# A decoder of two layers on one core: a new written-out order of every engine's steps, and rows in memory set 64 bytes apart

## The chip, the core and the metric
The kernel runs as one program on one core of a Trainium2 chip. The metric is the time of one execution in microseconds (us). Its five engines run programs of their own and meet only through semaphores: TensorE (PE: matmuls; PEld: their weight loads), VectorE (DVE), ScalarE (ACT), GpSimd (POOL) and SyncE (SP), which here only issues transfers.

## The reference
`x` is 32 sequences of 128 tokens with 128 channels; `ctx` has 256 channels. Each line adds to `x`:

```python
x = x + attn(layernorm(x))               # 16 heads of 8, grouped linear weights
x = x + xattn(ctx, layernorm(x), mask)   # 8 heads of 16
x = x + ffn(layernorm(x))                # 8 experts, 2 per token, one after the other; its own layernorm at the end
x = x + mamba(layernorm(x))              # convolution of 4 taps, 2 chunks of 64, 4 heads of 64, gate, rms norm
x = x + depool(layernorm(x), ctx, lens)  # rms norm, projection, a decaying scan over ctx, picked by position
x = x + lowrank(layernorm(x))            # 128 -> 32 -> 512, gelu, 512 -> 32 -> 128
```

## The kernel before
The 32 sequences are cut into 8 groups of 4 (`NG`, `G`; 512 tokens a group, one PSUM bank wide). Three stages follow each other.

**Stage A** is both attentions and the experts' gate. A group passes through seven lanes: Q (norm, q, k, v of attention 0), S (its 8 score pairs `s0` to `s7`, only for the row maxima), P (its scores again, transposed, exponentials and values; then `proj` and X1), K (keys and values from `ctx`), L (norm, query and maxima of attention 1), R (its exponentials, values and output, X2) and G (norm, gate, the ranks of the tokens, scatter to memory). Q splits q and k into three bf16 parts each (`parts`), stores them to `parts_out` in memory (L511, 1 KB a row), and loads them back as `terms_even` or `terms_odd` with six products of parts on 48 partitions (L517, four transfers of 384 KB a group). `s0` waits for those.

**The expert stage** gathers the tokens by expert; its order is a plain loop. **Stage C** has lanes L (norm 3 and X3, norm 4, convolution and the gate z, the time steps dt), M (the scan: per sequence one matmul with R (`seg`), an exponential, a product M, four matmuls (`y`); then Y, its squares and the output projection, X4), D (the scan over `ctx`: `tri`, `cu`, `OH`, `bnd`, `sel`) and N (norm 5, X5, norm 6, and the low-rank part: Pt, `v1`, gelu HF, `u2`, Qt, `v2`, X6, store).

What each engine does next is a written-out list. A lane is a generator with a fixed count of steps, each engine has its own version (many steps are empty on an engine), and `follow` takes them in the order of a list of (lane, group). `ordered` makes the list by sorting: step k of lane X of group g stands at g times the period plus the k-th number in X's row. These numbers are no waits; only their sorted order counts. Before, one list served all engines of a stage. Each engine runs strictly in its order, and waits on semaphores where an input is not there: so a step that waits holds up all that stands behind it on that engine. `s_pair` (two banks) takes each pair of score blocks until DVE has their maxima (`mx0` to `mx7`, L1247), so `s1` waits for `mx0`, and so on; `p_pair` does the same between the second scores (L1834, L1929) and ACT's exponential (L1002).

Lines of the two kernels differ by up to 23; the lines named below are those of before.

Of the kernel before, what the change touches and what calls it, by code (L numbers as in the profile page):

```python
# [29 lines left out]
NT = 6  # L30
H0, D0 = 16, 8
# [56 lines left out]
ORDER_A = ordered(T_A, {  # L88
# [39 lines left out]
T_C = 34.0  # L128
ORDER_C = ordered(T_C, {
    "L": [-11.05, -7.06, -3.07, -1.53, 4.04, 5.05, 6.31, 10.82, 15.53, 15.77, 17.59, 19.39, 19.88],  # L130
    "M": [20.92, 21.07, 22.68, 25.4, 28.71, 30.57, 30.87, 31.41, 34.97, 37.22],
    "D": [21.41, 27.09, 29.6, 38.75],
    "N": [39.28, 49.53, 51.37, 53.23, 56.62, 57.25, 63.95, 65.18, 74.26, 80.3, 121.14],
})

# [4 lines left out]
def build(nc, x, ctx_t, ctx_in, mask, m_t, l_t, w_in, w_p, w_r, w_conv, w_experts, w_v1, w_v2, out):  # L140
# [11 lines left out]
    with everything:  # L152
# [330 lines left out]
        def _(sp):  # L483
# [9 lines left out]
            def q_lane(g):  # L493
# [147 lines left out]
            load_f(0)  # L641
            follow(ORDER_C, {"L": l_lane, "M": m_lane, "D": d_lane, "N": n_lane})
            sp.wait_ge(stored, 16 * NG)

        @block.gpsimd
        def _(pool):
# [182 lines left out]

            follow(ORDER_A, {"Q": q_lane, "S": s_lane, "P": p_lane, "K": k_lane, "L": l_lane, "R": r_lane, "G": g_lane})  # L830

# [118 lines left out]

            follow(ORDER_C, {"L": l_lane, "M": m_lane, "D": d_lane, "N": n_lane})

        @block.scalar
        def _(act):
# [256 lines left out]

            follow(ORDER_C, {"L": l_lane, "M": m_lane, "D": d_lane, "N": n_lane})

        @block.vector
        def _(dve):
# [1075 lines left out]
```

## Time and profile before

| | |
|---|---|
| median of 3 runs | 1155.48 us (1153.07 to 1155.78) |
| the profiled execution | 1158.17 us, of which the span shown is 1156.4 us |
| busy, share of the span | PE 75%, PEld 49%, DVE 54%, ACT 40%, POOL 35% |
| mean granted TensorE clock | 0.821 of 2.4 GHz |
| stage A, experts, stage C | until about 560 us, until about 707 us, until the end |

A busy share of 75% says only that PE is the engine to look at; what a new order can change is where PE waits, and that is read per stage and per period (one group enters a stage and one leaves it, 8 times over).

### The profile page before, as it was taken

To read this page: it belongs to the slowest core of one execution; us is meant where nothing else is said; L and a number is where in the kernel's file an instruction comes from. 1 tells how busy PE (TensorE), PEld (TensorE's weight loads), DVE (VectorE), ACT (ScalarE), POOL (GpSimd) and SP (SyncE) were. 2 spreads that over 40 slices of the span, in tenths; PEclk is the share of its full clock that TensorE was granted. 3 is DMA by queue.
4 is the path that set the end of the run, shared out by engine and by line. 5 is a ranking of instruction groups with operands and counts; after the bars stand their busy time and mean duration, and the time that the engine had idled before them with its cause. 6 is when DMAs were issued, how large, how long until landed. Compare 5 with 4: busy or idle time off the path is not lost.

```text
span 1156.4 us, 20795 instructions
## 1 busy us (share of the span) xinstructions
PE 867.4 (75%) x7280; PEld 565.4 (49%) x7280; DVE 620.0 (54%) x1935; ACT 461.0 (40%) x905; POOL 408.2 (35%) x534
## 2 busy tenths in 40 slices
PE   2365998989898989865187682787978888787875
PEld 1123565656564656554076571353644545364442
DVE  1325576777777666442778373347364653736441
ACT  2032334444344424211054352446555454654531
POOL 4783031505051313221268584223233231423310
PEclk8577989999999969866599796777878888787875
DMA  6512140413131300200443341000010110000000
GB/s 215 151 46 102 51 134 26 136 51 111 47 103 56 93 6 7 66 10 1 131 127 103 109 139 40 0 28 28 1 37 1 37 37 1 29 1 28 9 10 10
DMA packets 56087, 66.98 MB, mean 58 GB/s; under 512 B 8302, under 2 KB 48499, under 8 KB 54192
## 3 DMA queue, kind: packets, MB, share of 16 engines
q1 hardware_dynamic: 51392, 55.35, 16.1%
q0 software_dynamic: 4592, 10.30, 2.6%
q8 instruction: 60, 0.98, 0.4%
q14 instruction: 43, 0.35, 0.1%
HBM read 40.59 MB, written 26.55 MB: 58 GB/s over the span
## 4 chain that ended last, share of the span: by engine, by line
PE 57%; DVE 16%; issue 9%; POOL 7%; ACT 6%; DMA 4%; SPq 1%; POOLq 0%; ACTq 0%; DVEq 0%
PE banks L2043 5%; PE banks L1755 5%; PE banks L1758 4%; PE banks L1803 4%; PE banks L1834 3%; PE banks L2090 3%; DVE mx L1247 3%; PE banks L2108 3%; PE banks L2112 2%; POOL slots L882 2%; PE banks L1903 2%; PE banks L1736 2%; DVE AT L1269 2%; PE banks L1926 2%; POOL fused L882 2%
## 5 line engine op out<-in xcount | busy, mean ns | idle before, releaser
L731 POOL TENSOR_TENSOR norm_rstd<-norm_ve,halfneg 128x4 f32<-128x4 f32 x56 | 57.1, 1019 | 378.0 <-DVE norm_ve L1242 327.3
L1002 ACT ACTIVATE PT<-banks 128x1024 f32<-128x1024 f32 x96 | 98.2, 1023 | 206.1 <-PE banks L1834 133.0
L1247 DVE TENSOR_REDUCE mx<-banks 128x8 f32<-128x1024 f32 x96 | 117.4, 1223 | 107.5 <-PE banks L1803 69.9
L1269 DVE RECIPROCAL AT<-banks 128x256 f32<-128x256 f32 x32 | 53.8, 1724 | 44.2 <-PE banks L1758 44.2
L1736 PE MATMUL banks<-ident,norm_xn 128*128 128x128 f32 x160 | 33.4, 347 | 47.5 <-ACT norm_xn L961 47.5
L961 ACT ACTIVATE norm_xn<-X,norm_shift,norm_rstd 128x128 f32<-128x128 f32 x128 | 52.4, 481 | 39.6 <-POOL norm_shift L733 39.6
L1755 PE MATMUL banks<-PT,V 128*32 128x128 f32 x1536 | 59.7, 304 | 0.0
L2043 PE MATMUL banks<-YNT,wconv 128*128 128x512 f32 x128 | 58.2, 599 | 0.0
L750 POOL TENSOR_TENSOR xb<-Xin,WR 128x512 f32<-128x512 f32 x8 | 10.1, 1262 | 135.5 <-DVE X L1317 135.5
L1755 PEld LDWEIGHTS banks<-PT,V 128*32 128x32 f32 x1536 | 45.8, 122 | 24.4 <-issue 22.9
L2017 PE MATMUL banks<-W,HS 128*128 x320 | 46.2, 288 | 15.3 <-issue 13.5
L1087 ACT ACTIVATE HS<-banks,wt 128x128 f32<-128x128 f32 x160 | 45.6, 368 | 26.3 <-PE banks L2003 26.3
L1926 PE MATMUL banks<-QT,KT 32*128 32x128 f32 x512 | 45.3, 326 | 13.2 <-ACT PT L1002 12.5
L1758 PE MATMUL banks<-PT,block 128*32 128x512 f32 x384 | 54.9, 648 | 0.0
L1736 PEld LDWEIGHTS banks<-ident,norm_xn 128*128 128x128 f32 x160 | 24.4, 181 | 62.4 <-issue 53.4
L1803 PE MATMUL banks<-terms_even 48*128 48x128 bf16 x512 | 28.6, 239 | 33.8 <-DVE mx L1247 15.2
L1926 PEld LDWEIGHTS banks<-QT,KT 32*128 32x128 f32 x512 | 38.1, 223 | 25.3 <-ACT PT L1002 19.0
L2017 PEld LDWEIGHTS banks<-W,HS 128*128 128x128 f32 x320 | 39.1, 192 | 22.1 <-issue 21.6
L2090 PE MATMUL banks<-R,after 128*128 128x512 f32 x64 | 47.7, 838 | 0.8 <-ACT EX L1148 0.8
L908 POOL TENSOR_TENSOR R<-tri,dA 128x512 f32<-128x512 f32 x32 | 33.5, 1046 | 37.5 <-DVE dA L1589 25.2
L1803 PEld LDWEIGHTS banks<-terms_even 48*128 48x128 bf16 x512 | 16.2, 102 | 61.9 <-DVE mx L1247 21.2
L2003 PE MATMUL banks<-xgT,wt 128*128 128x128 f32 x320 | 45.8, 290 | 0.5 <-issue 0.4
(297 smaller groups left out, 2062.3 us busy)
## 6 DMA issues: line engine op xcount, KB each, us to landing
parts_out<-parts SPq DMA_DIRECT2D x16, 384.0 KB, 2.6
terms_even<-parts_out SPq DMA_DIRECT2D x16, 384.0 KB
terms_odd<-parts_out SPq DMA_DIRECT2D x16, 384.0 KB
xg<-slots SPq DMA_DIRECT2D x40, 129.0 KB
CT<-in_ctx_t SPq DMA_DIRECT2D x8, 512.0 KB, 5.1
parts_out<-parts SPq DMA_DIRECT2D x16, 256.0 KB, 2.2
C<-in_ctx SPq DMA_DIRECT2D x8, 512.0 KB, 4.0
xg<-slots SPq DMA_DIRECT2D x40, 66.0 KB
```

Of the source, the lines that this page charges most:

```text
L731: pg.tensor_tensor(N.rstd[:], N.ve[:], halfneg[:, 0:G], ALU.pow).then_inc(pool_link, 1)
L1002: ac.activation(PT[:, at // 2 % NPT, 2 * (k % 2):2 * (k % 2) + 2, :].rearrange("p j n -> p (j n)"), p_pair, ACT.Exp, scale=scale).then_inc ...
L1247: v.tensor_reduce(mx[:, :, heads].rearrange("p b h -> p h b"), s_pair.rearrange("p (h b c) -> p h b c", h=2, b=G), AX.X, ALU.max).then_inc ...
L1269: v.reciprocal(AT[:, half], heads_sum[:, half]).then_inc(vec_link, 1)
L1736: ins = nc.tensor.transpose(dst[:, cols(b)], src[:, b, 0:D], ident[:])
L1755: mm(heads_out[32 * j:32 * j + 32, cols(b)], V[:, b, j, at * i:at * i + 32], pt[:, j, cols(b)], start=i == 0 and b == 0, stop=last and b = ...
L1758: ins = mm(heads_sum[32 * j:32 * j + 32, :], ones[:, at - width * i:at - width * i + 32], pt[:, j, :], start=i == 0, stop=last, skip_group ...
L1803: ins = mm(dst[:, cols(b)], first[rows, c, cols(b)], second[rows, c, cols(b)], start=b == 0, stop=closed, skip_group_check=True)
L1926: mm(dst[:, cols(b)], KT[g % 2][strip, i, cols(b)], QT[strip, cols(b)], start=b == 0, stop=False, skip_group_check=True)
L2017: ins = mm(bank[4 + Q % 2][:, cols(k)], HS[:, Q % 2, k, c, :], w("w2")[:, bass.ds(at_expert[k] + 128 * c, 128)], start=c == 0, stop=c == E ...
L2043: ins = mm(dst, wconv[:, i, a:a + n], YNT[:, :, i:i + S], start=i == 0, stop=i == TAPS - 1)
L2090: mm(bank[2][:, :], after[:], R[:, t % 2].rearrange("u h t -> u (h t)"), start=True, stop=True).then_inc(seg_psum, 1)
```

## The change
Three things. (1) All numbers of both tables are new, and each engine now sorts its own list: `SHIFTS_A` is empty, so in stage A all lists still agree, while `SHIFTS_C` moves some 30 steps on single engines in stage C. (2) With stage C's lane L now a group further ahead, VectorE gets one new wait, before X3 of group g, for X4 of group g-2, which stands ahead of it on the same engine. (3) The rows of `parts_out` lie 1088 bytes apart instead of 1024, so that the eight rows that make one partition of the terms are no longer one piece of 8 KB but eight of 1 KB. No operation is added or left out.

```diff
-def ordered(period, lanes, moved={}):
+def ordered(period, lanes, moved={}, shifts={}):
...
-            steps += [(at + t, rank, k, name, g) for k, t in enumerate(times)]
+            steps += [(at + t + shifts.get((name, k), 0.0), rank, k, name, g) for k, t in enumerate(times)]
...
-    "K": [-5.47, 17.51, 43.74, 47.15],
+    "K": [1.03, 14.35, 44.79, 45.92],
...
+ORDER_A = {e: ordered(T_A, TIMES_A, {("Q", 1): -16.5}, d) for e, d in SHIFTS_A.items()}
...
-    "L": [-11.05, -7.06, -3.07, -1.53, 4.04, 5.05, 6.31, 10.82, 15.53, 15.77, 17.59, 19.39, 19.88],
+    "L": [-44.31, -29.33, -25.5, -10.35, -0.74, 5.53, 9.55, 10.39, 11.49, 12.82, 19.33, 19.27, 24.83],
...
-    parts_out = nc.dram_tensor("parts_out", (2, 2, NT, 128, GT), BF16).ap()
+    parts_out = nc.dram_tensor("parts_out", (2, 2, NT, 128, GT + 32), BF16).ap()[:, :, :, :, 0:GT]
...
-                    src = out_g[operand].rearrange("k (a d c) n -> a k d (c n)", a=2, d=D0)
+                    src = out_g[operand].rearrange("k (a d c) n -> a k d c n", a=2, d=D0)
                     for a in range(2):
-                        sp.dma_start([QP, KP][operand][g % 2][64 * a:64 * a + NT * D0].rearrange("p c n -> p (c n)"), src[a]
+                        sp.dma_start([QP, KP][operand][g % 2][64 * a:64 * a + NT * D0], src[a]
...
+                if g >= 2:
+                    dve.wait_ge(x4_ready, g - 1)
                 v.tensor_tensor(X3[g % 2][:], tg[:], X2b[:, G * g:G * g + G, :], ALU.add).then_inc(x3_ready, 1)
```

**Place 1: TensorE in stage A, where group 3's maxima begin.** Before (names: `oh` is the gate's choice, whose ranks are L1969 to L1974; `terms_odd` alone is `s0` of group 3; `mp1` is the turning of attention 1's maxima, `nm1`; `CT0` is lane K's key matmul; `NM0,SEL0` with `terms_even` is a second score of group 2, and `PT,V0_0` the values behind it):

```order
L1834 MATMUL banks<-NM0,SEL0 128x512 x2
L1969 MATMUL banks<-oh,tri_bf 128x64
L1971 MATMUL banks<-oh,ones_bf 128x48
L1971 MATMUL banks<-oh,ones_bf 128x32
L1971 MATMUL banks<-oh,ones_bf 128x16
L1974 MATMUL banks<-oh,ones_bf 128x16 x4
L1803 MATMUL banks<-terms_odd 128x128 x8
L1743 MATMUL banks<-ident_bf,mp1 100x128 x4
L1866 MATMUL banks<-CT0,W 128x512 x2
```

The same place on TensorE now:

```order
L1889 MATMUL banks<-CT0,W 128x512 x2
L1992 MATMUL banks<-oh,tri_bf 128x64
L1994 MATMUL banks<-oh,ones_bf 128x48
L1994 MATMUL banks<-oh,ones_bf 128x32
L1994 MATMUL banks<-oh,ones_bf 128x16
L1997 MATMUL banks<-oh,ones_bf 128x16 x4
L1826 MATMUL banks<-terms_odd 128x128 x8
L1826 MATMUL banks<-terms_even 128x128 x8
L1857 MATMUL banks<-NM0,SEL0 128x512 x2
L1778 MATMUL banks<-PT,V0_0 32x128 x16
L1781 MATMUL banks<-PT,block0 32x512 x4
L1826 MATMUL banks<-terms_odd 128x128 x8
```

The key matmul has moved ahead of the ranks, and `nm1`, which came right after `s0`, now comes after `s1` (it is the next row), with a second score and its values in between. In the same way `nm0` of the next group, which was followed by a second score and then the query `q1`, is now followed by `q1` first; `q,k` stand ahead of the last values of P; the gate stands after a pair of values and not before. On DVE lane K's `negrow` and KT now stand ahead of `mx0`, and lane G's `pos` between `mx0` and `mx1`.

**Place 2: TensorE in stage C, lane M of group 1.** Before (`norm6_xn` turned, then `R,after` is `seg`, `M,xdt` is `y`, `cu` and `OH` are lane D, `YNT6,W` is `u1`, `Pt,V1w` is `v1`, `ones_f` the squares of Yz):

```order
L2121 MATMUL banks<-lf,tri 128x4
L2090 MATMUL banks<-R,after 128x512
L1736 MATMUL banks<-ident,norm6_xn 128x128 x4
L2090 MATMUL banks<-R,after 128x512
L2100 MATMUL banks<-M,xdt 64x128 x4
L2124 MATMUL banks<-cu,decay 128x512
L2090 MATMUL banks<-R,after 128x512
L2100 MATMUL banks<-M,xdt 64x128 x4
L2129 MATMUL banks<-ones_c,OH 128x1 x4
L2162 MATMUL banks<-YNT6,W 128x512
```

The same stretch on TensorE now, from its `seg3` on:

```order
L2113 MATMUL banks<-R,after 128x512
L2123 MATMUL banks<-M,xdt 64x128 x8
L2193 MATMUL banks<-Pt,V1w 128x512 x4
L2147 MATMUL banks<-cu,decay 128x512
L2152 MATMUL banks<-ones_c,OH 128x1 x4
L2198 MATMUL banks<-terms_even,W 32x512 x4
L2131 MATMUL banks<-ones_f,terms_even 128x1 x8
L2135 MATMUL banks<-woutn,Yz 128x128 x8
```

`tri` has moved from ahead of `seg0` to behind the first `y`, `cu` and `OH` to behind `v1`, and `u2` (`terms_even,W`), which came after the output and the turning of norm 4, now comes before the squares.

**Place 3: VectorE in stage C, the same lane.** Before (`bi`, `bw` and `OH` follow `cu` in lane D; `M` is the product that `y` waits for):

```order
L1612 TENSOR_TENSOR M<-EX,Gm 128x512
L1654 SCALAR_TENSOR_TENSOR cu<-C,cr,gb 128x128 x4
L1658 TENSOR_SCALAR bi<-banks 128x4
L1659 TENSOR_SCALAR bw<-bi 128x4
L1660 TENSOR_TENSOR bi<-bi,bw 128x4
L1662 TENSOR_SCALAR OH<-iota_row,bi 128x128 x4
L1612 TENSOR_TENSOR M<-EX,Gm 128x512
```

The same place on VectorE now:

```order
L1635 TENSOR_TENSOR M<-EX,Gm 128x512 x2
L1677 SCALAR_TENSOR_TENSOR cu<-C,cr,gb 128x128 x4
L1681 TENSOR_SCALAR bi<-banks 128x4
L1682 TENSOR_SCALAR bw<-bi 128x4
L1683 TENSOR_TENSOR bi<-bi,bw 128x4
L1685 TENSOR_SCALAR OH<-iota_row,bi 128x128 x4
L1635 TENSOR_TENSOR M<-EX,Gm 128x512 x2
```

Two products M now stand ahead of lane D's block instead of one; further on, `sel` stands ahead of X4 instead of behind it.

## Rows read from the trace of the kernel before

**Rows 1.** The page: shares of the chain that ended last, by engine
```profile
PE 57%; DVE 16%; issue 9%; POOL 7%; ACT 6%; DMA 4%; SPq 1%; POOLq 0%; ACTq 0%; DVEq 0%
```

**Rows 2.** Windows: stretch, length, busy us of each engine, clock, DMA share, GB/s
```profile
314.00:369.00 55.00, 48.89 (x638) 31.69 (x638) 40.01 (x107) 23.40 (x36) 17.94 (x21) 0.97 0.29 86
871.00:922.00 51.00, 41.15 (x199) 25.17 (x199) 27.06 (x96) 27.44 (x53) 14.99 (x18) 0.83 0.07 22
```

**Rows 3.** Waits of PE, 150 to 480 us: total us, times, longest
```profile
PE banks L1743 <- DVE run L1431: 10.5, 6, 2.0
PE banks L1803 <- DVE mx L1247: 8.7, 11, 1.4
PE banks L1926 <- ACT PT L1002: 7.8, 13, 1.1
PE banks L1803 <- ACT NM L1010: 6.9, 6, 1.2
```

**Rows 4.** Timeline of PE, one period of stage A: start, us, instructions, idle before
```profile
328.28 0.40 PE L1803 MATMUL banks<-terms_odd 48*128 48x128 bf16 x8 [1.16 <-ACT NM L1010]
...
351.43 0.43 PE L1743 MATMUL banks<-ident_bf,mp 128*100 128x128 bf16 x4 [1.69 <-DVE run L1431]
...
358.04 0.40 PE L1803 MATMUL banks<-terms_even 48*128 48x128 bf16 x8 [1.35 <-DVE mx L1247]
```

**Rows 5.** Chain that ended last: the same step in two neighbouring periods
```profile
310.89 3.36 DVE AT L1269 x2
...
364.46 3.36 DVE AT L1269 x2
```

**Rows 6.** Timeline of PE: the first group's projection
```profile
97.53 1.44 PE L1849 MATMUL banks<-W,AT 128*128 128x128 f32 x8 [3.02 <-DVE AT L1273]
```

**Rows 7.** Waits of PE, 772 to 1072 us
```profile
PE banks L2121 <- DVE lf L1647: 31.5, 6, 5.3
...
PE banks L2108 <- ACT terms_even L1156: 7.8, 6, 1.3
```

**Rows 8.** Timeline of PE, one period of stage C
```profile
871.14 1.95 PE L2049 MATMUL banks<-YNT,wconv 128*64 128x256 f32 x16
...
892.28 0.59 PE L2121 MATMUL banks<-lf,tri 128*128 128x4 f32 x2 [5.26 <-DVE lf L1647]
...
911.24 3.67 PE L2108 MATMUL banks<-ones_f,terms_even 128*128 128x1 f32 x16 [1.30 <-ACT terms_even L1156]
...
919.74 1.57 PE L2175 MATMUL banks<-terms_even,W 128*32 128x512 f32 x8
...
922.22 1.95 PE L2049 MATMUL banks<-YNT,wconv 128*64 128x256 f32 x16
```

**Rows 9.** Timeline of DVE in the same period
```profile
896.72 1.91 DVE L1654 SCALAR_TENSOR_TENSOR cu<-C,cr,gb 128x128 f32<-128x128 f32 x4
...
899.13 1.89 DVE L1662 TENSOR_SCALAR OH<-iota_row,bi 128x128 bf16<-128x128 f32 x4
```

**Rows 10.** Timeline of POOL in the same period
```profile
890.31 1.04 POOL L908 TENSOR_TENSOR R<-tri,dA 128x512 f32<-128x512 f32 x1 [0.32 <-DVE dA L1589]
```

**Rows 11.** Windows: two us inside the squares of stage C
```profile
912.00:914.00 2.00, 2.00 (x11) 2.00 (x11) 0.00 (x0) 2.00 (x5) 0.00 (x0) 0.50 0.03 8
```

**Rows 12.** Transfers, 26 to 28 us: packets, MB, share of 16 engines
```profile
q1 hardware_dynamic: 28, 0.23, 36.3%
```

**Rows 13.** Transfers, 21 to 23 us: packets, MB, share of 16 engines
```profile
q1 hardware_dynamic: 704, 0.69, 99.4%
```

**Rows 14.** Timelines of SP and PE: issue of the terms' loads and `s0`, groups 0 and 6
```profile
24.04 3.14 SPq L517 DMA_DIRECT2D terms_even<-parts_out  x4
...
43.18 0.61 PE L1803 MATMUL banks<-terms_even 48*128 48x128 bf16 x8 [9.99 <-DMA terms_even<-parts_out]
...
320.78 3.01 SPq L517 DMA_DIRECT2D terms_even<-parts_out  x4
...
349.34 0.40 PE L1803 MATMUL banks<-terms_even 48*128 48x128 bf16 x8
```

More of the change, by code:

```diff
@@ L82, in ordered @@
             at = g * period + moved.get((name, g), 0.0)
-            steps += [(at + t, rank, k, name, g) for k, t in enumerate(times)]
+            steps += [(at + t + shifts.get((name, k), 0.0), rank, k, name, g) for k, t in enumerate(times)]
     return [(name, g) for _, _, _, name, g in sorted(steps)]
 T_A = 50.0
-ORDER_A = ordered(T_A, {
[8 rows of a table removed]
+SHIFTS_A = {
+    "SP": {},
+    "POOL": {},
+    "ACT": {},
+    "DVE": {},
+    "PE": {},
+}
+TIMES_A = {
[7 rows of a table added]
+}
+ORDER_A = {e: ordered(T_A, TIMES_A, {("Q", 1): -16.5}, d) for e, d in SHIFTS_A.items()}
 def first_units(order, lanes):
@@ L109, in first_units @@
     return at
-MAX_AT = first_units(ORDER_A, {"S": (0, 7), "L": (4, 7)})
-EXP_AT = first_units(ORDER_A, {"P": (0, 7), "R": (0, 3)})
-ATT_AT = first_units(ORDER_A, {"P": (12, 12), "R": (8, 8)})
+MAX_AT = first_units(ORDER_A["PE"], {"S": (0, 7), "L": (4, 7)})
+EXP_AT = first_units(ORDER_A["PE"], {"P": (0, 7), "R": (0, 3)})
+ATT_AT = first_units(ORDER_A["PE"], {"P": (12, 12), "R": (8, 8)})
 def follow(order, lanes):
@@ L128 @@
 T_C = 34.0
-ORDER_C = ordered(T_C, {
-    "L": [-11.05, -7.06, -3.07, -1.53, 4.04, 5.05, 6.31, 10.82, 15.53, 15.77, 17.59, 19.39, 19.88],
[L131 to L134, printed above, removed]
+SHIFTS_C = {
+    "SP": {("L", 11): 1.14, ("M", 5): -3.6, ("M", 6): -3.93},
+    "POOL": {("L", 10): -5.72, ("M", 7): 6.22},
+    "ACT": {("D", 3): -7.12, ("L", 10): -4.66, ("L", 12): -2.32, ("M", 2): 2.35, ("M", 4): 0.81, ("M", 7): 2.51,
+           ("N", 4): 1.28},
+    "DVE": {("L", 3): -4.26, ("L", 10): -4.16, ("L", 12): -3.86, ("M", 0): 1.04, ("M", 1): 0.45, ("M", 7): 2.01,
+           ("N", 6): 4.11, ("N", 7): 3.53},
+    "PE": {("D", 0): 1.63, ("D", 1): 1.51, ("D", 3): -5.12, ("L", 9): 2.9, ("L", 11): 1.21, ("M", 3): 0.91,
+           ("M", 7): 4.56, ("N", 5): -1.61, ("N", 8): -2.53, ("N", 9): -2.05},
+}
+TIMES_C = {
+    "L": [-44.31, -29.33, -25.5, -10.35, -0.74, 5.53, 9.55, 10.39, 11.49, 12.82, 19.33, 19.27, 24.83],
+    "M": [20.67, 21.31, 21.91, 24.29, 26.37, 30.52, 30.99, 30.49, 38.73, 42.33],
+    "D": [23.68, 30.33, 32.57, 41.36],
+    "N": [42.77, 46.59, 48.03, 53.61, 56.72, 60.69, 62.32, 65.04, 69.68, 78.43, 85.77],
+}
+ORDER_C = {e: ordered(T_C, TIMES_C, {}, d) for e, d in SHIFTS_C.items()}
 N_VALUES, N_CONST, N_EXPERT, N_LATE, N_VEC = 6, 34, 14, 5, 5
@@ L641, in _ @@
             load_f(0)
-            follow(ORDER_C, {"L": l_lane, "M": m_lane, "D": d_lane, "N": n_lane})
+            follow(ORDER_C["SP"], {"L": l_lane, "M": m_lane, "D": d_lane, "N": n_lane})
             sp.wait_ge(stored, 16 * NG)
@@ L828, in g_lane @@
                 yield
[L830 removed]
+            follow(ORDER_A["POOL"], {"Q": q_lane, "S": s_lane, "P": p_lane, "K": k_lane, "L": l_lane, "R": r_lane, "G": g_lane})
             pool.wait_ge(tail_ready, 1)
@@ L949, in n_lane @@
                     yield
-            follow(ORDER_C, {"L": l_lane, "M": m_lane, "D": d_lane, "N": n_lane})
+            follow(ORDER_C["POOL"], {"L": l_lane, "M": m_lane, "D": d_lane, "N": n_lane})
         @block.scalar
@@ L1066, in g_lane @@
                 yield
-            follow(ORDER_A, {"Q": q_lane, "S": s_lane, "P": p_lane, "K": k_lane, "L": l_lane, "R": r_lane, "G": g_lane})
+            follow(ORDER_A["ACT"], {"Q": q_lane, "S": s_lane, "P": p_lane, "K": k_lane, "L": l_lane, "R": r_lane, "G": g_lane})
             for r in range(2):
@@ L1210, in n_lane @@
                 yield
-            follow(ORDER_C, {"L": l_lane, "M": m_lane, "D": d_lane, "N": n_lane})
+            follow(ORDER_C["ACT"], {"L": l_lane, "M": m_lane, "D": d_lane, "N": n_lane})
         @block.vector
@@ L1440, in g_lane @@
                 yield
-            follow(ORDER_A, {"Q": q_lane, "S": s_lane, "P": p_lane, "K": k_lane, "L": l_lane, "R": r_lane, "G": g_lane})
+            follow(ORDER_A["DVE"], {"Q": q_lane, "S": s_lane, "P": p_lane, "K": k_lane, "L": l_lane, "R": r_lane, "G": g_lane})
             dve.wait_ge(const_pool, N_CONST + N_EXPERT - 1)
@@ L1724, in n_lane @@
                 yield
-            follow(ORDER_C, {"L": l_lane, "M": m_lane, "D": d_lane, "N": n_lane})
+            follow(ORDER_C["DVE"], {"L": l_lane, "M": m_lane, "D": d_lane, "N": n_lane})
         @block.tensor
@@ L1979, in g_lane @@
                 yield
-            follow(ORDER_A, {"Q": q_lane, "S": s_lane, "P": p_lane, "K": k_lane, "L": l_lane, "R": r_lane, "G": g_lane})
+            follow(ORDER_A["PE"], {"Q": q_lane, "S": s_lane, "P": p_lane, "K": k_lane, "L": l_lane, "R": r_lane, "G": g_lane})
             at_expert = [None] * 4
@@ L2188, in _ @@
             pe.wait_ge(late_loaded, 48)
-            follow(ORDER_C, {"L": l_lane, "M": m_lane, "D": d_lane, "N": n_lane})
+            follow(ORDER_C["PE"], {"L": l_lane, "M": m_lane, "D": d_lane, "N": n_lane})
 def layout(i):
```

2 lines of the change are left out of this document (1 added, 1 removed), and 13 rows, old and new, of tables (ORDER_A, TIMES_A).

## The prediction
> **What bounds the kernel now.** I read the shares of the chain first: TensorE holds 57% of it and no other engine more than 16% [rows 1], so a gain must come from TensorE's program. Then the windows by stage: in stage A TensorE is busy 48.9 of 55 us at a clock of 0.97; in stage C 41.2 of 51 us at 0.83 [rows 2]. So stage A leaves about 6 us idle in a period, and stage C about 10 us and a third of its time at the lower of the two clock levels. The expert stage has a loop of its own that the edit doesn't touch. Its 147 us stay.
>
> Next, who is waited for in stage A. Four waits come to 33.9 us in 330 us, six periods: 5.65 us each [rows 3]. A period is the distance of the same step in the chain, 364.46 - 310.89 = 53.57 us [rows 5]; about 48 us of it is TensorE work. In stage C there are two large waits, for DVE's `lf` and ACT's squares [rows 7]; a period there is 922.22 - 871.14 = 51.1 us [rows 8].
>
> **Stage A, step by step.** A wait goes when other ready work stands between the two ends of it.
> - `nm1` waits 1.69 us [rows 4] for DVE's `pos` block of the gate, which itself needs the ranks. Now `s0`, a second score, a pair of values and `s1` stand between the ranks and `nm1`, some 4 us of work. DVE meanwhile must do KT, `mx0` and `pos`, and I find `nm1` free by the time it is reached. Minus 1.7 us.
> - The first second score of a group waits 1.16 us for ACT's copy of the turned maxima [rows 4]. Now `q1`, 1 us of matmuls, stands in between; it waits some 0.2 us for its own copy. Minus 1.0.
> - `s2` waits 1.35 us for `mx1` [rows 4]. Now `nm1` and a turning (0.9 us) stand between `s1` and `s2`, but `pos` (1.4 us of DVE) stands between `mx0` and `mx1`. I take 0.7 us as left. Minus 0.65.
> - In lane R the exponentials are waited for, 1.3 us a period (7.8 in six [rows 3]), and the other waits for maxima and for the attention's quotient. Spreading `st1` to `st3` between Q's and S's matmuls leaves about 0.35 us of 1.55. Minus 1.2.
> - What is late next: `s7` now stands between two pairs of values, where `mx6` is still queued on DVE behind X1, `mx5` and the statistics. It waits about 1 us. Plus 1.0.
>
> Together minus 3.55 us a period, and with six such periods minus 21.3. The period would be 50.0 us with 2.2 us of idle. The lower bound of the gain is the first wait alone, the one with the widest cover: 10.5 us [rows 3]. The upper bound is all four waits, 33.9 us. The first group's projection waits 3.02 us [rows 6], because DVE does Q's `rest` ahead of the quotient and `rest` needs `q,k`, which came after the values. Now `q,k` come first, and the quotient follows the values at once. That shifts about 1 us. Stage A: minus 22.
>
> **Stage C, step by step.** Lane M of a group starts when its turnings end (887.0 us in the period of [rows 8]). TensorE then stood 5.26 us, until `lf` let `tri` go, and `seg0` came behind it. `lf` isn't what `seg0` needs: that is R, ready at 890.31 + 1.04 = 891.35 us [rows 10]. With `tri` behind the first `y`, `seg0` starts at about 891.4 us instead of 892.7, 1.3 us earlier. Then DVE sets the pace: two M, then `cu` (1.91) and `OH` (1.89) with 0.5 us between [rows 9], then the other two. This makes `y2` wait some 1.5 us, where before `y` and `cu` were waited for in smaller portions. `v1` follows at 904.0 us instead of 906.3, then `cu`'s matmul, `OH` and `u2`, and the squares begin at about 910.4 us instead of 911.24 [rows 8]: ACT's squares are ready then, so the 1.30 us wait is gone. So lane M is 0.8 us shorter although `u2` is in it, and the stretch from the output to the next turnings is shorter by `u2`, which was 1.4 us of it (1.57 with its tail [rows 8]). Minus 2.2 us a period. Six periods give 13.2, the last group 0.8, since there `u2` isn't on the path. Against it: X3 of group 1 is now made ahead of group 0's dt, plus 0.8 us at the entry, and `sel` ahead of X4 delays the last group's tail by about 0.7. Stage C: minus 12.5. The new wait on X4 costs nothing: X4 of two groups before is ahead of it on DVE itself, by a whole period, and if it weren't, X3 would be late, which has some 2.5 us until it delays norm 5. Bounds for stage C: 5 us (only the earlier `seg0`, and only half the time) and 25 us (below).
>
> **The loads in pieces of 1 KB.** A piece of 8 KB took 0.363 x 16 x 2 / 28 = 0.415 us [rows 12], on six of the engines (36.3% is 5.8 of 16). A piece of 1 KB, here in stores, took 0.994 x 16 x 2 / 704 = 0.0452 us [rows 13], eight of them 0.361 us. Nothing in the change makes it more than six engines. A group's 192 pieces are 32 to an engine: 13.3 us now, 11.6 us at the rate of the small ones. Only group 0's loads are on the path (issued at 24.04, `s0` waits until 43.18 [rows 14]); no row shows a load in pieces of this size, so I take zero, with 1.7 us to either side. In the other groups loads end about 337 us where `s0` starts at 349.34 [rows 14]: 12 us of cover, some 10 in the shorter period. [...]
>
> **Sum.** Minus 22 - 12.5 + 0 = minus 34.5 us against the profiled execution's 1158.2 us: 1123.7. The median of the runs is 2.7 us below that execution, so 1121. I say 1122.
>
> **Rivals.**
> - *Half of it comes back.* DVE and ACT run strictly in order, and each gain above rests on slacks of 0.5 us (`mx0` before `s1`, the copy before the first second score). If each is missed by that much, stage A gives 11 us and stage C 6: 1138. For it: DVE is already busy 40 of 55 us [rows 2]. Against: the largest wait has 4 us of cover. 0.23, from 1132 to 1151.
> - *The clock.* The squares and the output take 7.3 us at 0.50 [rows 11]. Before them TensorE now has less idle time, with `cu`'s matmul and `u2` ahead of them. At 2.4 GHz they would take at most half: 3.6 us in seven groups, 25 us more, 1097. [...] Against: the matmuls ahead are narrow ones, and the clock fell here behind `v1` already. The opposite can happen too, one more slow stretch over `v1` and `u2`, some 4 us a period; then stage C gives nothing, 1137, which lies in the rival above. 0.10.
> - *The waits only change their names.* Each removed wait is paid at the next step (`s7`, `y2`): 1152 to 1159. 0.07.
> - *Slower: the terms come late.* If a load piece of 1 KB costs p, a group takes 256 p. From p = 91 ns on (23.3 us) each group's `s0` waits, and at 103 ns the lateness of seven groups and the first has eaten the 34.5 us. At 113 ns the time is 1177. [...] Against: the stores at 45 ns. 0.08.
>
> **Chances and range.** Forecast 0.52 (1104 to 1132), half 0.23, clock 0.10, same 0.07, slower 0.08. A measurement of this kernel tells about 0.3%, 3.5 us, from no change. So faster 0.85, same 0.07, slower 0.08. The range from 1104 to 1151 takes the forecast and the first rival and leaves out the rest.
>
> **What the new profile would show.** Period of stage A about 50 us, no wait of `nm1` for `pos`, a new one of `s7` for the maxima near 1 us. Stage C: `seg0` waits 4.4 us and `tri` nothing, no wait of the squares, a period of 48.9 us. The first `s0` near 43 us, and the loads' pieces near 46 ns. The prediction is wrong if DVE's share between `mx0` and `mx2` turns out to be the pace of stage A, or if TensorE's clock in stage C moves from 0.83 either way.

## The result, and the profile after

The changed kernel takes 1097.57 us (median of 4 runs, 1093.59 to 1104.1) against 1155.63 us: a ratio of 0.9504, 95% interval 0.9452 to 0.9555. The forecast was 1122, its range ended at 1104. The profiled execution took 1096.17 us, 62.0 less than the one before, where the sum had 34.5.

The first place to look is the page: the engine busy line of the kernel before, and of the changed one.

```profile
PE 867.4 (75%) x7280; PEld 565.4 (49%) x7280; DVE 620.0 (54%) x1935; ACT 461.0 (40%) x905; POOL 408.2 (35%) x534
```
```profile
span 1094.4 us, 20795 instructions
...
PE 834.1 (76%) x7280; PEld 538.4 (49%) x7280; DVE 612.0 (56%) x1935; ACT 462.1 (42%) x905; POOL 408.1 (37%) x534
...
PE 51%; DVE 16%; issue 13%; POOL 10%; ACT 5%; DMA 4%; SPq 1%; POOLq 0%; DVEq 0%; ACTq 0%
```

The same 7280 matmuls took 33.3 us less, at a mean granted clock of 0.849 (before 0.821). The rest of the 62 us, 28.7, is idle time of TensorE (1156.4 - 867.4 = 289.0 before, 1094.4 - 834.1 = 260.3 after). All terms of my sum were idle time; that the same work would be done at a higher granted clock was in it with zero.

**Stage A.** Windows from one `q1` to the next: of the kernel before two of the four periods of full work, the one behind them and the sum over six; then the changed kernel, where the fourth period is as the first (length, busy us of each engine, clock, DMA share, GB/s).

```profile
164.36:219.71 55.35, 49.51 (x624) 31.32 (x623) 38.76 (x104) 22.38 (x35) 16.03 (x20) 0.94 0.24 77
219.71:273.84 54.13, 47.87 (x624) 30.88 (x622) 38.62 (x104) 22.38 (x35) 18.58 (x23) 0.97 0.28 86
...
383.13:441.18 58.05, 51.83 (x607) 33.08 (x606) 38.12 (x91) 17.59 (x25) 14.73 (x17) 0.82 0.12 34
...
sum 325.63, PE 290.12 PEld 185.51 DVE 215.53 ACT 124.22 POOL 95.33; mean PE 48.35 PEld 30.92 DVE 35.92 ACT 20.70 POOL 15.89
```
```profile
161.12:211.22 50.10, 46.23 (x622) 29.99 (x623) 38.45 (x104) 22.50 (x35) 16.11 (x19) 1.00 0.31 87
211.22:262.95 51.73, 47.86 (x622) 30.75 (x623) 38.50 (x104) 22.61 (x35) 17.95 (x22) 0.97 0.30 87
262.95:316.24 53.29, 49.42 (x622) 31.47 (x623) 38.49 (x104) 22.61 (x35) 17.92 (x21) 0.94 0.35 86
...
366.34:413.74 47.40, 43.18 (x607) 27.84 (x607) 34.63 (x91) 17.92 (x25) 13.20 (x16) 1.00 0.19 50
...
sum 295.17, PE 272.76 PEld 175.97 DVE 212.93 ACT 125.48 POOL 95.66; mean PE 45.46 PEld 29.33 DVE 35.49 ACT 20.91 POOL 15.94
```

Length minus busy is 5.84 and 6.26 us before, and 3.87 in each full period after. But the same 46.2 us of work takes 47.9 at a mean clock of 0.97 and 49.4 at 0.94. Over six periods the stage gave 30.5 us, of which 13.1 are idle time (35.5 to 22.4) and 17.4 are clock (290.1 to 272.8), half of that in the period of 58.05 us alone.

The remaining waits, from the timeline of TensorE over one period after; these rows answer to [rows 4].

```profile
342.99 0.43 PE L1766 MATMUL banks<-ident_bf,mp 128*100 128x128 bf16 x4 [0.45 <-DVE run L1452]
...
344.79 0.40 PE L1826 MATMUL banks<-terms_even 48*128 48x128 bf16 x8 [0.93 <-DVE mx L1268]
...
353.47 1.16 PE L1949 MATMUL banks<-QT,KT 32*128 32x128 f32 x16 [0.22 <-ACT PT L1023]
...
356.85 0.40 PE L1826 MATMUL banks<-terms_even 48*128 48x128 bf16 x8 [0.26 <-DVE mx L1268]
...
362.19 0.40 PE L1826 MATMUL banks<-terms_even 48*128 48x128 bf16 x8 [1.11 <-DVE mx L1268]
...
365.23 0.40 PE L1766 MATMUL banks<-ident_bf,mp 128*96 128x128 bf16 x4 [0.19 <-DVE mp L1280]
366.34 1.10 PE L1910 MATMUL banks<-XT,W 128*128 128x512 f32 x2 [0.72 <-ACT XT L1058]
```

They are `nm1`, `s2`, an exponential, `s5`, `s7`, `nm0` and `q1`: 3.88 us.

**Stage C.** The same windows from one product for `dt` to the next. Before, the sum over six; after, a period of each kind and the sum.

```profile
sum 300.88, PE 246.16 PEld 150.64 DVE 157.56 ACT 164.86 POOL 91.11; mean PE 41.03 PEld 25.11 DVE 26.26 ACT 27.48 POOL 15.18
```
```profile
874.74:919.83 45.09, 38.17 (x200) 21.75 (x199) 25.87 (x96) 27.43 (x54) 15.17 (x18) 0.89 0.09 24
919.83:969.80 49.97, 42.69 (x199) 25.56 (x198) 26.43 (x96) 27.42 (x54) 15.17 (x18) 0.80 0.06 17
...
sum 279.73, PE 238.29 PEld 138.32 DVE 153.87 ACT 162.82 POOL 88.19; mean PE 39.72 PEld 23.05 DVE 25.64 ACT 27.14 POOL 14.70
```

21.15 us in six periods: 13.3 idle (54.7 to 41.4), 7.9 clock. Four of the six periods take 45 us and two take 50, with the same idle time (6.9 and 7.3). What differs is seen in the timeline of TensorE, a fast group and then a slow one; it answers to [rows 8].

```profile
894.98 2.07 PE L2113 MATMUL banks<-R,after 128*128 128x512 f32 x2 [4.37 <-POOL R L929]
...
910.13 2.07 PE L2147 MATMUL banks<-cu,decay 128*128 128x512 f32 x2
...
912.21 1.52 PE L2198 MATMUL banks<-terms_even,W 128*32 128x512 f32 x8
913.66 1.95 PE L2131 MATMUL banks<-ones_f,terms_even 128*128 128x1 f32 x16
915.47 2.03 PE L2135 MATMUL banks<-woutn,Yz 128*128 128x128 f32 x16
...
959.87 3.58 PE L2131 MATMUL banks<-ones_f,terms_even 128*128 128x1 f32 x16
963.31 3.76 PE L2135 MATMUL banks<-woutn,Yz 128*128 128x128 f32 x16
```

The first R is waited for 4.37 us, and the squares for nothing. Squares and output take 4.0 us at full clock (4.0 to 4.2 in the five fast groups; the clock is 1.00 from 914 to 916 us) and 7.3 at half (0.50 from 961 to 963 us). `cu`'s matmul stands at 0.50 in the fast group (910.13 to 912.20 us). Before, squares and output took 7.15 to 7.5 us in all eight groups; beside [rows 8, 11] these are the matmul of `cu`, at a clock of 1.00 (898.7 to 899.7 us), and the output of the same period, at 0.50 (915 to 918 us):

```profile
898.68 1.13 PE L2124 MATMUL banks<-cu,decay 128*128 128x512 f32 x2 [0.77 <-DVE cu L1654]
...
914.76 3.76 PE L2112 MATMUL banks<-woutn,Yz 128*128 128x128 f32 x16
```

**The loads.** The transfers from 26 to 30 us, where only the loads run; this answers to [rows 12].

```profile
q1 hardware_dynamic: 399, 0.40, 39.9%
```

The issue of group 0's loads on SP, and the first score on TensorE (timelines; [rows 14]):

```profile
23.80 7.28 SPq L538 DMA_DIRECT2D terms_even<-parts_out  x4
```
```profile
45.15 0.61 PE L1826 MATMUL banks<-terms_even 48*128 48x128 bf16 x8 [12.34 <-DMA terms_even<-parts_out]
```

A piece of 1 KB took 0.399 x 16 x 4 / 399 = 0.064 us, and group 0's first score came 2.0 us later. Not all of this is the pieces' price. Run e1 below has the same loads beside the old orders (0.374 x 16 x 4 / 384 = 0.062 us a piece), and there the score was only 0.6 us late; e2, with the new orders and the old loads, had it at 42.57 us. The loads' share of the 16 engines' time was 36.3% before [rows 12], 37.4% in e1 and 39.9% here, which is 5.8, 6.0 and 6.4 of 16; the trace doesn't name the engines.

```profile
43.79 0.61 PE L1803 MATMUL banks<-terms_even 48*128 48x128 bf16 x8 [10.83 <-DMA terms_even<-parts_out]
```

### The profile page after: what moved, and what is told of

Its sections match the earlier page's. It is cut to its first block, busy times and chain, and to the rows that moved or that the text cites. A ratio compares the mean times of both kernels' runs of the same rounds, so it can differ in the third digit from the quotient of the medians.

```text
span 1094.4 us, 20795 instructions
## 1 busy us (share of the span) xinstructions
PE 834.1 (76%) x7280; PEld 538.4 (49%) x7280; DVE 612.0 (56%) x1935; ACT 462.1 (42%) x905; POOL 408.1 (37%) x534
## 3 DMA queue, kind: packets, MB, share of 16 engines
q1 hardware_dynamic: 62144, 55.35, 17.8%
## 4 chain that ended last, share of the span: by engine, by line
PE 51%; DVE 16%; issue 13%; POOL 10%; ACT 5%; DMA 4%; SPq 1%; POOLq 0%; DVEq 0%; ACTq 0%
PE banks L2066 5%; PE banks L1778 3%; PE banks L2113 3%; DVE mx L1268 3%; PE banks L1826 3%; PE banks L1949 3%; PE banks L1781 3%; PE banks L1857 3%; PE banks L1926 3%; PE banks L2193 2%; POOL slots L903 2%; POOL fused L903 2%; PE banks L1759 2%; PE banks L2135 2%; PE banks L2131 2%
## 5 line engine op out<-in xcount | busy, mean ns | idle before, releaser
L2113 PE MATMUL banks<-R,after 128*128 128x512 f32 x64 | 48.9, 856 | 36.8 <-POOL R L929 35.7
L1759 PE MATMUL banks<-ident,norm_xn 128*128 128x128 f32 x160 | 31.2, 330 | 56.4 <-ACT norm_xn L982 56.4
L1759 PEld LDWEIGHTS banks<-ident,norm_xn 128*128 128x128 f32 x160 | 23.0, 171 | 75.4 <-issue 52.7
L1778 PE MATMUL banks<-PT,V 128*32 128x128 f32 x1536 | 53.6, 282 | 0.0
L1781 PE MATMUL banks<-PT,block 128*32 128x512 f32 x384 | 51.0, 603 | 0.0
L939 POOL TENSOR_TENSOR yr<-yse,halfneg 128x4 f32<-128x4 f32 x8 | 8.1, 1006 | 113.4 <-DVE yse L1653 113.4
L1949 PE MATMUL banks<-QT,KT 32*128 32x128 f32 x512 | 42.0, 308 | 8.2 <-ACT PT L1023 6.9
L1778 PEld LDWEIGHTS banks<-PT,V 128*32 128x32 f32 x1536 | 40.3, 112 | 15.9 <-issue 13.5
L2026 PE MATMUL banks<-xgT,wt 128*128 128x128 f32 x320 | 46.2, 291 | 0.4 <-issue 0.4
L1949 PEld LDWEIGHTS banks<-QT,KT 32*128 32x128 f32 x512 | 35.2, 208 | 20.6 <-ACT PT L1023 12.6
L2016 PE MATMUL banks<-ident,xg 128*128 128x128 f32 x80 | 17.0, 298 | 36.8 <-DMA xg<-slots 25.3
```

Of the source, the lines that this page charges most:

```text
L1759: ins = nc.tensor.transpose(dst[:, cols(b)], src[:, b, 0:D], ident[:])
L1778: mm(heads_out[32 * j:32 * j + 32, cols(b)], V[:, b, j, at * i:at * i + 32], pt[:, j, cols(b)], start=i == 0 and b == 0, stop=last and b = ...
L1781: ins = mm(heads_sum[32 * j:32 * j + 32, :], ones[:, at - width * i:at - width * i + 32], pt[:, j, :], start=i == 0, stop=last, skip_group ...
L1949: mm(dst[:, cols(b)], KT[g % 2][strip, i, cols(b)], QT[strip, cols(b)], start=b == 0, stop=False, skip_group_check=True)
L2113: mm(bank[2][:, :], after[:], R[:, t % 2].rearrange("u h t -> u (h t)"), start=True, stop=True).then_inc(seg_psum, 1)
```

## Experiments

### Which part brings what

Four kernels: the pitch and the pieces alone, the orders alone, and the order of one stage alone (the latter three without the new pitch).

```
# e1: before, plus
+    parts_out = ... (2, 2, NT, 128, GT + 32), BF16).ap()[:, :, :, :, 0:GT]
+    src = out_g[operand].rearrange("k (a d c) n -> a k d c n", a=2, d=D0)
# e2: after, minus these two lines
# e3: e2 with the old times of stage C, no SHIFTS_C, no wait on x4_ready
# e4: e2 with the old times of stage A
```

> The kernel before with the rows at a pitch of 1088 B and the loads in pieces of 1 KB, both old orders kept. In the profile of the changed kernel such a piece took about 68 ns beside other traffic, and the first score of group 0 came 2.0 us later. If that is the price of this part: 1157 to 1158 us, plus 2. If the pieces help (11.6 us for a group instead of 13.3, as for the small stores): 1154. If they were late in every group: over 1165.

> The changed kernel with the old pitch of 1024 B and loads in pieces of 8 KB. If the pieces of 1 KB cost 2 us at group 0 and are hidden otherwise: 1095 to 1096 us. If they matter in the new, shorter periods too, more than that comes back: below 1092.

> Only the new order of stage A; old order of stage C, no wait on X4, old pitch. Two theories. By the waits alone (idle time of TensorE fell by some 14 us between the stages' profiles, my forecast said 22): 1134 to 1141 us with the clock between 150 and 450 us at 0.92 as before. By waits and clock (the idle gaps that remain are too small to let the granted clock fall, so that the 17 us of busy time come too): 1121 to 1126 us, with the clock there at 0.97 or more and stage C's clock as before.

> Only the new order of stage C with its shifts and its wait on X4; old order of stage A, old pitch. By the waits alone (my forecast: 12.5 us; the profiles give 16): 1139 to 1143 us. With the clock of the squares and the output at full in most groups, as in the changed kernel: 1124 to 1128 us. Its sum with the A part tells whether the two are independent: together they should give 60 us.

Measured: e1 1158.2 us, ratio 1.0006 (0.9985 to 1.0028). e2 1094.2 us, 0.9466 (0.9433 to 0.9498). e3 1128.8 us, 0.9739 (0.9710 to 0.9767). e4 1127.7 us, 0.9736 (0.9701 to 0.9771). e4 lies where I expected it if the clock comes along (1124 to 1128), e3 between its two ranges (1121 to 1126 with the clock, 1134 to 1141 without). So the orders are the whole gain; stage A gives 28.7 us, stage C 29.8, and their sum, 58.5, is near the 63 of both together. The pieces of 1 KB cost 0.7 us by e1 and 4.4 by e2 beside the changed kernel; neither is told from nothing. Window 150 to 450 us of e3: TensorE's clock is 0.97, before 0.92.

### Does the clock bring time without a moved step?

I filled gaps with products of 128x128 in float32 that nothing reads. First e5 (changed kernel, 32 a group ahead of the first R), e6 (kernel before, 36 ahead of `lf`) and e7 (kernel before, 12 ahead of `nm1`), then the same with about half as many, since such a product turned out to be two passes of some 0.12 us:

```
# e5, e6, f1 (16, no new pitch), f2 (18): in m_lane behind the products of G
+                if g >= 1:
+                    for _ in range(32):
+                        mm(bank[5][:, 0:128], after[:], after[:], start=True, stop=True)
# e7, f3 (6): in l_lane ahead of nm1
+                    for _ in range(12):
+                        mm(one[:, 0:128], ident[:], ident[:], start=True, stop=True)
```

> The changed kernel with 32 products more a group in stage C (groups 1 to 7), of 128x128 float32, whose result nothing reads, put where TensorE stands 4.37 us for the first R. At the full clock such a product takes 0.115 us in a row, so they fill 3.7 us and delay nothing. Theory 1: the low clock behind that gap (6.8 us in each group) and at v1 to u2 (3.4 to 13.7 us) comes from TensorE having stood; filled, the gap lets the clock stay up, and 5 us a group of low clock on working TensorE go: a period of 41 to 43 us, 1065 to 1080 us in all. Theory 2: the clock has nothing to do with the gap: 1098 us, or some us more if the fillers run at the low clock and push the first R's product back.

> The kernel before, orders untouched, with 36 such products a group (groups 1 to 7) where it stands 5.26 us for lf: 4.1 us of filling. If the clock alone, without a single moved step, brings time in stage C (theory 1): the squares and the output go at 2.4 GHz as in the changed kernel or the 6.8 us stretch behind the gap goes, 3 to 5 us a period, 1120 to 1137 us. If the order is what counts and the clock only follows it (theory 2): 1157 us.

> The kernel before with 12 such products a group in stage A (groups 1 to 7), where TensorE stands 1.69 us for pos: 1.4 us of filling, no step moved, no wait shorter. Stage A has a low stretch of 3.4 us right behind this gap in every second period (from 296.2 us) and one behind the next cluster of gaps (from 320.1 us). Theory 1: the first kind goes, 3 of them, 1.6 us each: 1152 us; if the second kind goes with it, 1145 us. Theory 2: 1157 us.

Measured: e5 1106.2 us (0.9502, 0.9434 to 0.9570), e6 1163.4 us (1.0034, 0.9993 to 1.0076), e7 1162.9 us (1.0033, 0.9989 to 1.0077). The filling ran some 3 us too long in stage C and 1.1 in stage A, so these three tell little: in e6 a delay of 3 us a group cost 3 to 4 us in all.

> The changed kernel with 8 KB loads (as the run with the orders alone) and 16 filling products a group in the gap ahead of stage C's first R. A product of this kind is two passes of 0.115 us, which the run with 32 showed: 7.3 us were filled there instead of 3.7. Now 3.7 us are filled and nothing is pushed back. Theory 1 (the clock is what TensorE's standing makes it): the low stretches of 6.8 us behind the gap go and those in v1 to the output are rarer; periods of 41 to 43 us instead of 45 to 50, 1070 to 1082 us, a ratio of 0.925 to 0.935 to the kernel before. Theory 2 (the order alone counts): 1094 us as without the filling, 0.946.

> The kernel before with 18 such products a group in its gap ahead of lf, 4.1 of 5.26 us, no step moved or pushed back. With 36 the products ran 8.3 us and pushed the lane back by 3.1 us, and the time rose by 3 us only, while the 6.8 us low stretch behind the gap was gone. Theory 1: now the gain of that is left: 2 to 3 us a period, 1136 to 1146 us. If the low stretch in the squares goes as well, 1120 us. Theory 2: 1157 us.

> The kernel before with 6 filling products a group in stage A's gap ahead of nm1: 1.4 of 1.69 us, no step moved or pushed back. With 12 they ran 2.8 us, 1.1 us too long, in seven groups; the time rose by 3 to 5 us. Theory 1: the low stretches right behind this gap go, one in every second period, 3 of 1.6 us: 1149 to 1153 us. Theory 2: 1157 us.

Measured: f1 1110.4 us (0.9591, 0.9540 to 0.9643), f2 1153.8 us (0.9960, 0.9931 to 0.9988), f3 1155.6 us (0.9989, 0.9955 to 1.0023). My theory 1, a filled gap gives the clock and the clock gives time, fell: f2 has 4.6 us where it promised 10 to 20, and f1 is some 14 us slower than e2 (0.9591 to 0.9466). In f2 the clock did rise, to 0.90 to 0.93 in three of four periods (0.79 to 0.83 before), but these periods still took 49.2 to 49.8 us. The timeline of TensorE in f1 shows why, and POOL's below it:

```profile
897.41 3.84 PE L2105 MATMUL banks<-after 128*128 128x128 f32 x32
901.86 1.12 PE L2116 MATMUL banks<-R,after 128*128 128x512 f32 x2 [0.61 <-POOL R L929]
...
908.43 1.13 PE L2116 MATMUL banks<-R,after 128*128 128x512 f32 x2 [2.51 <-POOL R L929]
...
922.02 3.58 PE L2134 MATMUL banks<-ones_f,terms_even 128*128 128x1 f32 x16
```
```profile
900.77 2.04 POOL L929 TENSOR_TENSOR R<-tri,dA 128x512 f32<-128x512 f32 x2 [0.32 <-DVE dA L1612]
902.76 1.02 POOL L752 TENSOR_TENSOR norm_rstd<-norm_ve,halfneg 128x4 f32<-128x4 f32 x1
...
905.76 1.34 POOL L752 TENSOR_TENSOR norm_rstd<-norm_ve,halfneg 128x4 f32<-128x4 f32 x1
...
907.34 2.04 POOL L929 TENSOR_TENSOR R<-tri,dA 128x512 f32<-128x512 f32 x2
```

The first R's product ran at full clock (1.12 us at 1.00; 2.07 at 0.50 in the changed kernel), but the third R was made no sooner, since two norms and `cr` stand ahead of it on POOL. TensorE waited for it 2.51 us. The gap had only moved, closer to the squares, and these took 3.58 us at 0.50. So two more kernels: POOL's third and fourth R ahead of the norms, with the filling (g1) and without (g2).

```
 # e2's shifts of stage C
-    "POOL": {("L", 10): -5.72, ("M", 7): 6.22},
+    "POOL": {("L", 10): -5.72, ("M", 7): 6.22, ("D", 0): 1.3, ("L", 3): 4.0, ("L", 0): 4.0},
```

> The run with the filled gap (16 products, 8 KB loads), and on POOL the third and fourth R ahead of the roots for norm 4 and norm 3. Without this move the filled gap gave the clock back in lane M, but TensorE then stood 2.51 us for the third R, in front of v1 and the squares, and these ran at the low clock in most groups: 1110 us. Theory 3 (the clock pays only where TensorE is the pace, and a gap moves to where the next engine is the pace): without the wait for R lane M is 1.5 to 2.5 us shorter than with it, 1085 to 1100 us. If DVE's M then is waited for by as much: 1105 to 1110 us. Theory 1 in its plain form (filling always pays): below 1085 us.

> The same move on POOL without any filling, against 1094 us (the orders alone). In the fast groups the third R is not waited for, since seg0 and seg1 run at the low clock and take as long as POOL does. Theory 3: little, 1090 to 1096 us. If an earlier R lets lane M end earlier all the same: 1080 to 1088 us.

Measured: g1 1082.3 us (0.9351, 0.9307 to 0.9395), faster than both kernels and 1.2% faster than e2, which has the same loads; g2 1097.6 us (0.9469, 0.9433 to 0.9504), as e2. The two edits pay only together. Each lies just outside the range of theory 3, g1 on the fast side and g2 on the slow one. A window of g1:

```profile
863.23:904.84 41.61, 38.16 (x232) 24.17 (x231) 25.62 (x96) 27.34 (x54) 15.99 (x18) 1.00 0.09 26
```

41.6 us at a clock of 1.00, in which 3.8 us of the 38.16 busy ones are filling.

Last, the kernel before with only the two gaps right ahead of the squares filled, where TensorE is the pace behind them:

```
# g4: in v1 ahead of the wait for the third HF; and ahead of the squares' wait
+                        for _ in range(3):
+                            mm(bank[7][:, 0:128], after[:], after[:], start=True, stop=True)
+                for _ in range(5):
+                    mm(bank[2][:, 0:128], after[:], after[:], start=True, stop=True)
```

> The kernel before, no step moved, with 3 filling products where v1 stands 0.77 us for HF and 5 where the squares stand 1.30 us for ACT: 1.84 of 2.07 us, the two gaps just ahead of the stretch at 0.50. Here TensorE is the pace behind them. If it is those gaps that make the squares and the output slow: 3.5 us a period in seven groups, 1128 to 1135 us. If the clock falls for what lies further back (the waits for M and cu, the 5.26 us gap): 1156 us.

Measured: 1141.9 us (0.9836, 0.9803 to 0.9870), 17.8 us less with no step moved and eight products a group added. The timeline of TensorE in a group where it worked:

```profile
851.73 1.38 PE L2105 MATMUL banks<-after 128*128 128x128 f32 x10
853.12 2.24 PE L2110 MATMUL banks<-ones_f,terms_even 128*128 128x1 f32 x16
855.22 2.03 PE L2114 MATMUL banks<-woutn,Yz 128*128 128x128 f32 x16
```

From the second group on the squares took 2.2 to 2.75 us (3.7 before), but the output behind them took 2.03 us, as at full clock, in two of these seven groups only, and 3.6 to 3.8 us in the other five: the low stretches became shorter and did not go. The gain is 17.8 us where I expected 21 to 28 for this branch.

### Single steps

What a step is worth is taken here from the ratios to the kernel before, not from the medians.

```
# e8: after, u2 behind the turning for norm 4; on DVE Qt behind st5
+ PE ("N", 8): 5.0, ("N", 9): -0.6      DVE ("N", 8): 7.5
# f4: after, nm1 right behind the group's first score
+ SHIFTS_A["PE"] = {("L", 9): -2.75}
# g3: after, tri ahead of the first R's product
- PE ("D", 0): 1.63
+ PE ("D", 0): -2.0
# h1: before, nm1 between s1 and s2         h2: before, tri behind y0
+ PE ("L", 9): 0.58                        + PE ("D", 0): 4.1
```

> The changed kernel with u2 put back behind the turning for norm 4 (and the step that reads it on DVE behind the statistics), as the order before had it. TensorE then comes to the squares 1 us earlier and stands for ACT's squares, some 1.0 us more idle just ahead of them. Theory 1: with that idle piece the clock is low in the squares and the output, as it was before the change (10 us stretches): about 3.5 us a period in the five groups that are fast now, 1113 to 1120 us. Theory 2: only the wait, under 1 us a period, 1098 to 1103 us.

> The changed kernel with one step of stage A put back on TensorE: nm1 right behind the first score of the next group, ahead of a second score, a pair of values and a score. It waits for pos again, some 2.5 to 3.5 us instead of 0.45, and s2 waits less. By the waits alone: 1.5 us more a period in six periods, 1107 us. With the clock (the gap again ends in low stretches of 3.4 us): another 1.6 us in three to six periods, 1111 to 1117 us. If the place of this step is worth nothing: 1098 us.

> The changed kernel with one step of stage C put back on TensorE: tri ahead of the first R's product, so that it waits for lf. By the step as my forecast priced it, 1.3 us a group in seven groups: 1106 us. If a moved gap changes the clock as the put-back nm1 did in stage A (28 us for one step, of which idle time was some 17): 1112 to 1120 us. If seg0 wasn't the gain: 1098 us.

> The kernel before with one step of stage A moved on TensorE: nm1 behind k1, a second score, a pair of values and s1 instead of right behind s0. Taken back in the changed kernel this step cost 28 us, which is the whole gain of the new order of stage A (28.7 us). If it carries that gain alone: 1127 to 1135 us. By its wait alone, 1.7 us a period in six or seven periods as I forecast: 1145 to 1148 us. If the wait turns up again at s2 or at st0 of lane R: 1155 us.

> The kernel before with one step of stage C moved on TensorE: tri behind the first y instead of ahead of the first R's product. By my forecast's price, 1.3 us a group in seven or eight groups: 1146 to 1148 us. If the shorter gap brings the clock too, as its return in the changed kernel cost 12 to 14 us: 1142 to 1146 us. If DVE's order (cu and OH between the M) takes it back: 1155 us.

Measured: e8 1105.5 us (0.9533, 0.9486 to 0.9581), not told from the changed kernel's 0.9504; the wait for the squares that I expected didn't come back either, so it tells nothing of the clock. f4 1126.9 us (0.9728, 0.9680 to 0.9776), 26 us lost by one step. g3 1110.0 us (0.9587, 0.9544 to 0.9631), some 10 us lost, though its interval touches the changed kernel's. h1 1142.9 us (0.9867, 0.9828 to 0.9906), 15 us won by one step. h2 1153.1 us (0.9942, 0.9910 to 0.9975), 7 us. I had the sizes wrong in most of these: f4 lost more than even its branch with the clock (1111 to 1117), h1 lies between the wait alone (1145 to 1148) and the whole gain of stage A (1127 to 1135), h2 near the branch in which DVE takes the gain back (1155).

One period of f4 as a window, in its timeline the wait for `pos`, and one period of h1 as a window:

```profile
325.35:380.07 54.72, 48.04 (x622) 30.80 (x623) 38.60 (x104) 22.50 (x35) 17.94 (x21) 0.97 0.30 79
```
```profile
352.11 0.42 PE L1766 MATMUL banks<-ident_bf,mp 128*100 128x128 bf16 x4 [3.42 <-DVE run L1452]
```
```profile
321.00:372.68 51.68, 47.90 (x623) 30.88 (x622) 38.27 (x104) 22.49 (x35) 17.48 (x21) 0.97 0.28 82
```

f4 idles 6.68 us a period where the changed kernel idles 3.87; the difference, 2.8, is nearly the wait of 3.42 instead of 0.45. h1 idles 3.78: this one step brings all the idle time that the new order of stage A brings.

What `pos` itself waits for isn't the same in the two orders. On DVE the block for `pos` begins with `lsum`. First f4, then the kernel before:

```profile
348.67 1.41 DVE L1354 SCALAR_TENSOR_TENSOR KT<-banks,WP,MBp 128x512 f32<-128x512 f32 x2
...
351.12 0.17 DVE L1443 TENSOR_REDUCE lsum<-lex 128x4 f32<-128x32 f32 x1
```
```profile
350.43 0.19 DVE L1422 TENSOR_REDUCE lsum<-lex 128x4 f32<-128x32 f32 x1 [1.83 <-ACT lex L1063]
```

In f4, as in the changed kernel, DVE does KT and `mx0` first. In the kernel before it stood idle for 1.83 us until ACT had `lex`, so ACT was the end of the wait of `nm1` there.

## Why the prediction was wrong

**The step that failed** is the one that stood in the prediction as a rival with a tenth: the clock. In the sum it was zero. I read one mean clock per stage (0.97 and 0.83 [rows 2]) and took it for a property of the stage. The windows above put its price beside it: the same period of stage A costs 46.2, 47.9 or 49.4 us of TensorE. In the twelve periods measured, six in each stage, the change gave 51.6 us, 26.4 of idle time (13.1 + 13.3) and 25.2 of clock (17.4 + 7.9, rounded). The other term that was off is stage A's idle time: 3.55 us a period, 21.3 in six, was forecast, and 13.1 was found. The idle time alone, with the ends of the stages, is 28.7 us, inside what I called the likeliest. What filling is worth differs from run to run: two gaps of 0.77 and 1.30 us filled ahead of the squares were worth 1.6% (g4), while f2, which fills most of stage C's longest gap (4.1 of 5.26 us), gave 0.4%, and f1 lost 1.3% against e2.

**The rival with the right number was not right.** It said 1097 and the median is 1097.57. But it had all of the surplus in the squares of seven groups, 25 us. Stage C's clock gave 7.9 in six periods, since two of them are slow (42.7 us of work, where the kernel before has 40.6 to 41.5), and since in the fast ones `cu`'s matmul now runs at half clock, 2.07 us instead of 1.13. (The slow branch of that rival was also added up wrongly: stage C without its 12.5 us is 1134.5, not 1137.) The other 17.4 us came in stage A, where no case of mine had a gain by clock. This rival's half holds: 4.0 us at 1.00 where 7.3 were at 0.50. The traces give the clock as a share of full speed only; none shows the 2.4 GHz I named for it, and no sum uses that figure. Nor does a run show that the width of the matmuls ahead counts, which I held against this rival: behind the same `u2` the squares took 1.95 us in the fast group and 3.58 in the slow one.

**Stage A.** A period at full clock is 50.10 us, forecast 50.0, by two errors that cancel: 3.87 us of idle time instead of 2.2, and 46.2 of work instead of 47.8. The pair from the chain, 53.57 us [rows 5], wasn't the mean period either, which was 54.7 over four. Step by step: `nm1` waits 0.45 (forecast 0); the first second score waits no more, but `q1` 0.72 and `nm0` 0.19 (forecast 0.2); `s2` 0.93 (0.7); lane R and the maxima 0.48 (0.35); `s7` 1.11 (1.0). The direction of each was right and every rest too small; that each new wait is a queue on DVE or ACT behind which the same operations still stand is my reading, and no run separates it. The widest cover was the best term: h1 shows that `nm1`'s move alone brings the idle time down to 3.78. The first projection's wait fell only from 3.02 to 2.75 us. Yet it starts 53.2 us behind the first score in e2 and 52.7 in the changed kernel, 54.4 before, so the 1 us forecast for this entry is there; the later first score hides it in the changed kernel (97.83 us, before 97.53 [rows 6], in e2 95.72).

**One step's price.** I priced `nm1` by its wait, 1.7 us a period, some 10 in all, and named that the lower bound. Alone it brought 15 us, and taken back it cost 26. Taken back, `nm1` waits 3.42 us, twice what it waited in the kernel before, since on DVE KT and `mx0` now stand ahead of `pos` (the rows above). And the low stretches come back: 48.0 us of work in each of the three periods from 215.84 us, where the changed kernel has 46.2 in two of four. `tri`, priced at 9 us, brought 7 alone and cost some 10 when taken back: that term was about right.

**Stage C.** The idle term was right: 13.2 us forecast in six periods, 13.3 found. The first R is waited for 4.37 us (4.4); the squares wait for nothing (so forecast) and start 38.9 us into the period (39.3). In its parts there is some luck: `y2` waits 0.74 us instead of 1.5, `v1` starts 31.7 us into the period instead of 32.9, and `cu`'s matmul at half clock takes most of that back. The period is 45 or 50 us instead of 48.9, and that is clock.

**The loads.** Nothing to gain, as forecast: e1 is at 1.0006. The price of a piece was too low, 0.064 us instead of 0.045 taken from the stores, so a group takes 256 x 0.064 = 16.4 us, an estimate for six engines (for 6.4, the share that was found, 15.4). The first score is 2.0 us late, just outside my 1.7, but 0.6 in e1 with the same loads. The point from which every group is late, 0.091, isn't reached, and the rival on the slow side fell. 0.064 is 42% above 0.045, and no run shows where that comes from: the stores held 99.4% of the 16 engines' time [rows 13] and the loads 39.9%, and the pitch of 1088 B and the pieces of 1 KB stand in the same runs (e1 and the changed kernel), so neither has a price of its own.

**Open.** Which gaps lower the clock, and from what length. f3 filled most of the one ahead of `nm1` and its time can't be told from the kernel before; g4 filled two and won; the runs of one kernel spread over 19 us (g1: 1072.7 to 1091.4). That the surplus is clock is shown by the windows, and g4 shows that the clock brings time without a moved step; what makes a single group slow and the next one fast is not.

## What to carry to other kernels

Before costing a new order, divide the busy time of one period by what it costs at full clock: where TensorE is the pace and its granted clock is below 1, that difference can be won or lost beside the waits, and here it was half of the result (25.2 of 51.6 us). Price the removed waits first, then ask where the gap that remains will stand: right ahead of a long stretch of matmuls it can cost twice, as idle time and as clock (g4: 17.8 us by the clock alone, for two gaps of 2.07 us together in each of seven groups). Filling a gap paid here only where the engine behind it could keep up; when f1 lost, the next queue (POOL's R) was the thing to reorder, and both together gave 1.2% over the same orders and loads without them (0.9351 to 0.9466).

## What I had not expected of the hardware

Two gaps of 0.77 and 1.30 us, with 1.7 us of matmuls between them, were worth 1.6% of the whole time: filled, the squares and the output behind them took 4.3 to 6.5 us a group (from the second on) instead of 7.15 to 7.5. A load in pieces of 1 KB cost 0.064 us a piece, at 39.9% of the 16 engines' time, where the same size in stores cost 0.045 at 99.4% [rows 13]; and SP needed 7.28 us to issue four such loads where it had needed 3.14 [rows 14] (7.56 in e1). A product of 128x128 in float32 stands in the profile as two passes of some 0.12 us (f1: 16 products, 32 records, 3.84 us).
